# Turning the gathered token rows of units 11 to 31 by block-exchanging DMAs and 32x32 VectorE transposes instead of TensorE

### Which function is being tuned?

```python
h = _layernorm(x) * (1 + cb) + sb                      # x: 4 x 2048 x 256
probs = transpose(softmax(einsum('ntd,de->nte', h, gate_w)), (0, 2, 1))
g, m = top_k(probs, k)                                 # k = 512 tokens per expert and batch
xin = vmap(lambda xb, mb: xb[mb])(h, m)                # gather
h1 = gelu(einsum('nekd,edf->nekf', xin, w1))
y = g[..., None] * einsum('nekf,efd->nekd', h1, w2)
out = zeros(...).at[flat_idx].add(y)                   # scatter-add
x = x + gb * out.astype(bfloat16)
```

### What was edited?

From unit 11 (`CROSS`, the first unit of the ninth weight load) on, TensorE no longer turns the rows. SyncE instead issues 16 SBUF-to-SBUF transfers per unit that bring the four groups of 32 tokens and the four groups of 64 channels of `rows_in` into each other's place in a new tile `rows_q`; each transfer has 32 x 4 pieces of 64 floats. VectorE then transposes the 32x32 squares of `rows_q` into `xf`, after `lo` of block 4 of the unit before. ScalarE's modulation reads `xf` instead of PSUM. Channels come out in another order over the partitions, so the first weights of loads 8 and up are fetched in four transfers by a permuted view, and the modulation columns are brought into that order by 16 small transfers early in the kernel. `rows_q` takes the place of one of the two `res_t` tiles, so that six buffers for `load_x1` become five. The exchanges stand in SyncE's program between the other transfers (`exchange_until(u)` issues those of all units up to u+1 that are still outstanding). Four unused semaphores are dropped.

```diff
         w_raw = sbk("w_raw", [P, 4 * H])
         w1_raw = w_raw[:, 0:KD * H].rearrange("p (k h) -> p k h", k=KD)
         w2_raw = w_raw[:, KD * H:2 * KD * H].rearrange("p (k d) -> p k d", k=KH)
+        SQ = 32
+        NQ = P // SQ
         w1_v = w1.rearrange("e (k p) h -> e p k h", p=P)
+        w1_q = w1.rearrange("e (i k a) h -> e i a k h", k=KD, a=SQ)
         w2_v = w2.rearrange("e (k p) d -> e p k d", p=P)
         scratch = sbk("scratch", [P, 4 * GB * D])
         slot_lo_f = sbk("slot_lo_f", [P, B, ST, E])
...
         FIRST_OF = [next(u for u in range(NU) if UNITS[u][0] == n) for n in range(NL)]
         LAST_OF = [max(u for u in range(NU) if UNITS[u][0] == n) for n in range(NL)]
 
+        CROSS_LOAD = E
+        CROSS = FIRST_OF[CROSS_LOAD]
         SPLIT_IN = [(None, None, 0, 0)] + [(LAST_OF[n - 2] + 1 if n > 1 else 0,) * 2 + (LAST_OF[n - 2] + 2 if n > 1 else 1,) * 2
                                            for n in range(1, NL)]
         assert all(SPLIT_IN[n][0] < FIRST_OF[n] and SPLIT_IN[n][2] <= FIRST_OF[n] for n in range(1, NL))
...
         place = [sbk(f"place{n}", [P, ST, P], BF16) for n in range(2)]
         lists = [sbk(f"lists{n}", [P, VALS, CT]) for n in range(2)]
         rows_in = [sbk("rows_in0", [P, CT, RW])]
-        sbk("apart_rows", [P, 24])
+        cb1_q = sbk("cb1_q", [P, B, KD])
+        sbc_q = sbk("sbc_q", [P, B, KD])
+        sbk("apart_rows", [P, 8])
         rows_in.append(sbk("rows_in1", [P, CT, RW]))
         warm = sbk("warm", [P, 1])
         decay = sbk("decay", [P, KD])
...
         f_g = sem("g_cur_ready")
         f_in = [sem(f"rows_gathered{n}") for n in range(2)]
         f_T = sem("rows_turned")
+        f_ex = sem("row_quarters_exchanged")
+        f_mod = sem("modulation_by_quarters")
         f_add = [sem(f"rows_added{b}") for b in range(B)]
         r_x1s = [sem(f"x1_stored{n}") for n in range(2)]
...
         rows_y = [sbf(f"rows_y{n}", [P, CT, D]) for n in range(2)]
         sbf("apart_w2", [P, 240])
         w2_s = [[sbf("w2_00", [P, KH, D], F32R)]]
-        res_own = [sbf(f"res_t{n}", [P, TT, D])[:] for n in range(2)]
+        res_own = [sbf("res_t0", [P, TT, D])[:]]
+        rows_q = sbf("rows_q", [P, CT, NQ, KD * SQ])
         w2_s[0].append(sbf("w2_01", [P, KH, D], F32R))
         sbf("apart_h", [P, 80])
         HF = 4
...
                     sp.dma_start(wmod_sb[:, :, first * D:(first + parts) * D],
                                  wmod[:, first * D:(first + parts) * D].rearrange("(k p) n -> p k n", p=P)).then_inc(s_wm[n], 16)
 
+                def load_w1(n):
+                    if n < CROSS_LOAD:
+                        sp.dma_start(w1_raw[:], w1_v[LOADS[n]]).then_inc(f_w1, 16)
+                    else:
+                        for i in range(NQ):
+                            sp.dma_start(w1_raw[i * SQ:(i + 1) * SQ], w1_q[LOADS[n], i]).then_inc(f_w1, 16)
+
+                def modulation_by_quarters():
+                    sp.wait_ge(s_kept, 4)
+                    for cols, quarters in ((cb1, cb1_q), (sbc, sbc_q)):
+                        for i in range(NQ):
+                            for k in range(KD):
+                                h, p = divmod(i * KD * SQ + k * SQ, P)
+                                sp.dma_start(quarters[i * SQ:(i + 1) * SQ, :, k], cols[p:p + SQ, :, h],
+                                             allow_slow_non_contiguous=True).then_inc(f_mod, 16)
+
+                crossed = [CROSS]
+
+                def exchange_until(u):
+                    while crossed[0] < NU and crossed[0] - 1 <= u:
+                        v = crossed[0]
+                        crossed[0] += 1
+                        sp.wait_ge(f_n, v + 1)
+                        sp.wait_ge(f_T, v)
+                        for g in range(NQ):
+                            for i in range(NQ):
+                                sp.dma_start(rows_q[i * SQ:(i + 1) * SQ, :, g, :],
+                                             rows_in[v % 2][g * SQ:(g + 1) * SQ, :, i * KD * SQ:(i + 1) * KD * SQ])\
+                                    .then_inc(f_ex, 16)
+
                 for k in range(KD):
                     sp.dma_start(cT[:, k, :], c[:, k * P:(k + 1) * P].rearrange("b p -> p b"),
                                  allow_slow_non_contiguous=True).then_inc(s_c, 16)
...
                         sp.wait_ge(s_lo, 1)
                         sp.dma_start(w1_raw[:], w1_v[0]).then_inc(f_first, 16)
                         sp.dma_start(w2_raw[:], w2_v[0]).then_inc(f_first, 16)
+                    if s == 4:
+                        modulation_by_quarters()
                     if 3 <= s < 3 + ZEROS:
                         if s == 3:
                             sp.wait_ge(s_one, 1)
...
                         store_probs(sp, 0)
                     if s == PAIR_AT + 3:
                         sp.wait_ge(f_ws, 2)
-                        sp.dma_start(w1_raw[:], w1_v[LOADS[1]]).then_inc(f_w1, 16)
+                        load_w1(1)
 
 
                 def load_acc(k):
...
 
                 for n in range(1, NL):
                     if n >= 2:
+                        exchange_until(SPLIT_IN[n - 1][1])
                         sp.wait_ge(f_ws, 4 * (n - 1) + 2)
-                        sp.dma_start(w1_raw[:], w1_v[LOADS[n]]).then_inc(f_w1, 16)
+                        load_w1(n)
+                    exchange_until(SPLIT_IN[n - 1][3])
                     sp.wait_ge(f_ws, 4 * (n - 1) + 4)
                     sp.dma_start(w2_raw[:], w2_v[LOADS[n]]).then_inc(f_w2, 16)
                     if n == 2:
...
 
                 for k in range(GB):
                     sp.wait_ge(o_out[k], 16)
+                exchange_until(SPLIT_IN[NL - 1][3])
                 sp.wait_ge(f_ws, 4 * NL)
                 for k in range(GB, GB + AHEAD_R):
                     load_x1(k)
+                exchange_until(DONE_IN[SUM_ORDER[1]] + 1)
                 for k in range(GB, GB + AHEAD_A):
                     load_acc(k)
                 for k in range(GB, NG):
+                    exchange_until(FINISH_IN[SUM_ORDER[k // GB]])
                     store(k)
                     if k + AHEAD_A < NG - GB:
                         load_acc(k + AHEAD_A)
...
 
                     b = UNITS[u][1]
                     act.wait_ge(f_T, u + 1)
+                    if u == CROSS:
+                        act.wait_ge(f_mod, 16 * 2 * NQ * KD)
                     if u >= 1:
                         act.wait_ge(f_x, u)
+                    from_, shift, by = (xf, sbc_q, cb1_q) if u >= CROSS else (turned_in(u), sbc, cb1)
                     for k in range(KD):
-                        ins = act.activation(xf[:, k, :], turned_in(u)[:, k, :], ACT.Identity, bias=sbc[:, b, k:k + 1],
-                                             scale=cb1[:, b, k:k + 1])
+                        ins = act.activation(xf[:, k, :], from_[:, k, :], ACT.Identity, bias=shift[:, b, k:k + 1],
+                                             scale=by[:, b, k:k + 1])
                     ins.then_inc(f_xf, 1)
                     act.wait_ge(f_xf, u + 1)
                     if u >= 1:
...
 
                     raw, parts, at = quarter_of(n % 2, q)
                     if n >= 1:
-                        act.wait_ge(f_w1 if q < 2 else f_w2, 16 * n)
+                        if q < 2:
+                            act.wait_ge(f_w1, 16 * (n + (NQ - 1) * max(n - CROSS_LOAD + 1, 0)))
+                        else:
+                            act.wait_ge(f_w2, 16 * n)
                     elif q == 0:
                         act.wait_ge(f_first, 32)
                         act.wait_ge(s_ga, 5 * B)
...
                     if u >= 1:
                         dve.wait_ge(f_H, KH * u)
                     dve.tensor_tensor(xT[1][:], xf[:], xT[0][:].bitcast(F32), ALU.subtract).then_inc(f_x, 1)
+
+                def turn_squares(u):
+
+                    dve.wait_ge(f_ex, 16 * NQ * NQ * (u - CROSS + 1))
+                    dve.wait_ge(f_x, u)
+                    dve.transpose(xf[:].rearrange("p k (t b) -> p t k b", b=SQ),
+                                  rows_q[:].rearrange("p c g (k a) -> p (c g) k a", a=SQ)).then_inc(f_T, 1)
 
                 def keep_gates(u):
...
                         if m == 6:
                             for w in work[3:]:
                                 split_lo(*w)
+                        if m == 4 and CROSS <= u + 1 < NU:
+                            turn_squares(u + 1)
                         if u == NU - 1 and m % 2 == 1:
                             direct(u - 1, m // 2)
                 for t in range(CT):
...
                         turn(u)
                     if u >= 1:
                         layer2(u - 1, between_tiles(u))
-                    if EARLY <= u < NU - 1:
+                    if EARLY <= u < CROSS - 1:
                         turn(u + 1)
                     if EARLY <= u < NU - LISTED:
                         make_list(pe, u + LISTED)
```

(2 more changed lines are left out.)

### What does the profiler show before the change?

One profiled execution on the slowest core, in us unless ns is written; L12 is line 12 of the kernel. 1 busy time (PEld: TensorE's weight loads), 2 busy tenths in 40 slices (PEclk: granted clock), 3 DMA queues, 4 the chain that ended last, 5 costly groups with the idle time before them and its releaser, 6 DMA issues.

```text
span 1068.8 us, 18744 instructions
## 1 busy us (share of the span) xinstructions
PE 1038.3 (97%) x6942; PEld 920.6 (86%) x6942; DVE 727.7 (68%) x1680; ACT 791.6 (74%) x1238; POOL 459.8 (43%) x422
## 2 busy tenths in 40 slices
PE   7989999999998999999999999999999999999998
PEld 6778888888877888899999999999999999998897
DVE  5588999998878888975445565455555544557746
ACT  3758888888577878777777776677777677777773
POOL 2034323323344444445554445554444555444474
PEclk8999999999999999999999999999999999999999
DMA  8065767443239454456333424545335344266863
GB/s 262 0 139 163 230 180 159 120 81 79 64 111 128 124 160 121 120 127 160 55 55 85 120 41 88 146 90 137 59 81 139 56 118 78 51 191 194 288 176 121
DMA packets 96891, 130.85 MB, mean 122 GB/s; under 512 B 17312, under 2 KB 82464, under 8 KB 95776
## 3 DMA queue, kind: packets, MB, share of 16 engines
q1 hardware_dynamic: 62960, 84.11, 25.0%
q0 software_dynamic: 33024, 44.75, 23.8%
q10 hardware_dynamic: 816, 0.79, 0.2%
HBM read 78.96 MB, written 42.27 MB: 113 GB/s over the span
## 4 chain that ended last, share of the span: by engine, by line
PE 81%; DVE 8%; ACT 6%; issue 4%; DMA 0%; POOL 0%; DVEq 0%; ACTq 0%; POOLq 0%
PE psum L1970 32%; PE psum L1940 29%; PE psum L1758 8%; PE psum L1866 4%; PE psum L1914 2%; PE psum L1777 2%; PE psum L1888 1%; DVE st L1244 1%; PE psum L431 1%; DVE w_raw L1497 1%; DVE hs L1308 1%; DVE hit L217 1%; PE psum L1811 1%; DVE x L1320 1%; ACT tx L1081 1%
## 5 line engine op out<-in xcount | busy, mean ns | idle before, releaser
L1970 PE MATMUL psum<-xT,w 128*128 128x512 f32 x1536 | 365.3, 395 | 1.8 <-DVE xT L1534 1.3
L1940 PE MATMUL psum<-w,hidT 128*128 128x256 f32 x3072 | 358.8, 277 | 1.3 <-DVE hidT L1547 1.3
L1940 PEld LDWEIGHTS psum<-w,hidT 128*128 128x128 f32 x3072 | 355.4, 188 | 3.7 <-DVE hidT L1547 1.7
L963 POOL DMA_INDIRECT ffn_rows<-rows_y,idx_cur x120 | 215.0, 1792 | 306.0 <-issue 248.3
L1970 PEld LDWEIGHTS psum<-xT,w 128*128 128x128 f32 x1536 | 284.3, 188 | 62.9 <-DVE xT L1534 1.7
L1547 DVE TENSOR_TENSOR hidT<-hf,hidT 128x512 fp32r<-128x512 f32 x256 | 176.0, 691 | 188.9 <-ACT hidT L1221 188.6
L1217 ACT ACTIVATE hf<-psum 128x512 f32<-128x512 f32 x256 | 152.9, 597 | 75.5 <-PE psum L1970 54.9
L453 POOL DMA_INDIRECT rows_in<-x_rows,idx_cur x128 | 131.4, 1027 | 85.9 <-DVE idx_cur L424 50.3
L1221 ACT ACTIVATE hidT<-hf 128x512 fp32r<-128x512 f32 x256 | 161.8, 632 | 8.2
L1119 ACT ACTIVATE rows_y<-psum,g_cur 128x256 f32<-128x256 f32 x124 | 51.9, 470 | 84.8 <-PE psum L1940 84.8
L413 DVE TENSOR_TENSOR place<-row_id,slot_u 128x1024 bf16<-128x1024 bf16 x64 | 76.3, 1222 | 1.1
(11 more groups left out here) (209 smaller groups left out, 1231.6 us busy)
## 6 DMA issues: line engine op xcount, KB each, us to landing
w_raw<-in_L_ffn_w SPq DMA_DIRECT2D x30, 1024.0 KB, 6.4
x_rows<-x SPq DMA_DIRECT2D x16, 516.0 KB, 4.0
x_buf<-in_L_attn_x SPq DMA_DIRECT2D x16, 512.0 KB, 6.1
ffn_rows<-scratch SPq DMA_DIRECT2D x8, 1024.0 KB, 8.0
x_buf<-bias_bc POOLq DMA_DIRECT2D x16, 512.0 KB, 7.7
scratch<-x_rows SPq DMA_DIRECT2D x12, 512.0 KB, 7.9
out_x<-scratch SPq DMA_DIRECT2D x12, 512.0 KB, 7.5
w_raw<-ffn_rows SPq DMA_DIRECT2D x12, 512.0 KB, 6.5
```

The source lines that it names most:

```text
L963: pool.indirect_dma_start(acc_dram[b], bass.IndirectOffsetOnAxis(ap=idx_cur[u % 4][:, t:t + 1], axis=0), rows_y[u % 2][:, t, :], None, com ...
L1940: ins = pe.matmul(y_tile(u, t), hidT[qs][:, k, t * P:(t + 1) * P], w2_s[n % 2][qm][:, k, :], start=(x_ == 0), stop=(x_ == len(terms) - 1))
L1970: ins = pe.matmul(h_bank(u, m), w1_s[n % 2][qs][:, k, m * P:(m + 1) * P], xT[qm][:, k, :], start=(x_ == 0), stop=(x_ == len(terms) - 1))
```

### How long did it take before?

| what | value |
|---|---|
| median of 3 runs | 1069.47 us (1069.01 to 1070.56) |
| the profiled execution's own time | 1070.55 us |
| its span | 1068.8 us |
| TensorE (matmul) busy | 1038.3 us, 97% |
| VectorE busy | 727.7 us, 68% |
| ScalarE busy | 791.6 us, 74% |
| GpSimd busy | 459.8 us, 43% |
| mean granted TensorE clock | 0.994 |
| chain of waits, shares of the span | PE 81%, DVE 8%, ACT 6%, issue 4% |

### What happened to the run time?

Change in run time: +2.8%.

| | before | after |
|---|---|---|
| median | 1070.01 us (1069.01 to 1070.97, 4 runs) | 1100.78 us (1092.88 to 1103.72, 4 runs) |
| the profiled execution's own time | 1070.55 us | 1103.72 us |
| its span | 1068.8 us | 1101.9 us |
| mean granted TensorE clock | 0.994 | 0.975 |

The ratio is 1.0278, 95% interval 1.0256 to 1.0299: the changed kernel is 2.8% slower.

The account below looks back on a forecast made before the run. TensorE was taken to bound the kernel where the change acts. 1069.5 - 21.8 (transposes removed) + 2.5 (exchanges mostly hidden) + 11 (last exchange's stall) = 1061 us, range 1048 to 1084.

Parts of the forecast that it names:

- What is taken from TensorE: Units that lose their turn: eight transposes keep TensorE busy 1.04 us; taking 21 of them away removes 21.8 us.
- The last exchange: Behind four accumulator loads on SyncE: issue ends near 1035, landing near 1041, unit 30's second layer stalls some 11 us.
- The length of an exchange: From normalised rows to landing: sixteen issues 7 us, packets at most 8.7 us, with landing and scatters 10 to 13 us.
- Mostly hidden, 2.5 us lost in all: Exchanges before the last: landing in 10 to 13 us against about 12.7 us available, they cost 2.5 us altogether.
- The named way to the other side: 256-byte packets take 100 ns or more, twenty units stall 1.5 us each: about 1089 us; slower by over 0.2%: 0.27.

### Why was the prediction wrong?

The forecast was 1061 us, faster; measured were 1100.78 us for 1070.01 before, slower by 2.8%. The main cause is the order of SyncE's program. The 16 transfers that exchange the rows of a unit (one expert on one batch's rows) occupy its queue for 10.6 us, and the transfers that sum up the output stood behind them. With those transfers put ahead of the exchange and of the second layer's weight load, nothing else changed, the kernel took 1078.93 us, 21.9 us less; with only the last exchange put ahead of the last accumulator loads 1088.66 us, 12.1 us less; with both 1068.05 us. (The gains are differences of medians; the changed kernel's own four runs spread over 11 us, those of the others over 2 to 5.)

- **What is taken from TensorE: the step right, its size too high.** 21 turns at 1.04 us were to be worth 21.8 us. An undisturbed unit fell from 23.27 to 22.41 us, so 21 units gave 18.1 us. The 1.04 us overlap with the neighbours: before, the next matmuls began at 783.86 us, 0.87 us after the first transpose at 782.99.
- **The last exchange: right in its path, and near in size by luck.** It was forecast to wait behind four accumulator loads and to stall TensorE for some 11 us in unit 30. TensorE waited 10.56 us there. But its issue was put at 7 us and took 10.5, and its landing was put 6 us behind the issue and was seen at most 1.6 us behind it (1060.44 to 1062.05 us); the two errors nearly cancel. With the lower clock the unit took 12.4 us longer than before. The edit that moves this exchange alone shortened the unit by 10.2 us.
- **The length of an exchange: one term missed, the sum held.** Sixteen issues were priced at 7 us, from four large loads that took 1.75 us. They took 10.6 us. From normalised rows to VectorE's turn it was 12.9 us in a unit where nothing else was late (unit 24) and 13.4 us in unit 21, for a forecast of 10 to 13. VectorE waited for an exchange in 15 units, 29.6 us in all and 17.0 us without the last one. It was largely hidden all the same: where nothing else was late a unit lost at most 1.3 us by it (units 11 and 17).
- **"Mostly hidden, 2.5 us lost in all": the step that failed.** The exchange was judged only by when it lands, not by what it holds back in the queue it is issued from. In the units 12, 15, 18 and 21 the accumulator's load went out behind 16 exchange transfers and the second layer's weight load (829.61 us in unit 21, 10 us after its first layer's start; before, it went out at that start). ScalarE waited for it, VectorE for ScalarE, and TensorE up to 4.1 us for VectorE's `place` tile, from which the slot list is made. These four units took 13.4 us more than before, for 3.4 us less that were due.
- **The clock: not in the sum.** In the four units behind those, TensorE ran without a gap at a granted clock of 0.89 to 0.93; in unit 22 it stood at 0.50 (1.2 GHz) for some 4 us just after 4.9 us of idle time. These four took 5.6 us more than before, for 3.4 less. Where the transfers were put ahead, the idle time was gone and the clock of unit 22 read 1.00. So the idle time cost more than its length: 16.8 us above 22.4 in the four units, where TensorE waited 15.1 us for `place`, and 9 us more in the four behind.
- **The named way to the other side** (packets of 100 ns beside the scatters, each exchange late by 1.5 us) came near the time, 1089 us, by another mechanism. The packets were not that slow: by an estimate from the pages of the profile, the 51,024 added ones took 22 ns each of a DMA engine's time (25.0% of 16 engines over 1068.8 us before, 30.5% over 1101.9 us after). With a quarter of the bytes in the same 16 transfers the kernel still took 1093.27 us: three quarters of the bytes are worth some 7.5 us, of about 50 us that the ledger below counts as lost.

The ledger by unit, against before: 18.1 us gained; 25.8 us lost in and behind the units 12, 15, 18 and 21; 12.4 us in unit 30, which had no turn to lose; 7.5 us in the units 27 and 28 (54.9 us for 49.2, less 1.7 due); 3.9 us in single units, 3.4 of them in 11, 17 and 25, where VectorE waited 2.0 to 2.1 us for the exchange; 1.6 us ahead of the first stretch that lost its turn. Sum: 33.1 us, as the profiled spans differ. The 1.6 us vary from run to run: that point was reached at 528.2 us before, at 529.9 in the changed kernel, and at 527.1 to 529.0 in the other four, which have the same program up to there. Of the 7.5 us the trace shows the same pattern (VectorE 3.6 us behind ScalarE's rounding of an accumulator, TensorE 5.4 us behind `place`), in a stretch where the next exchange precedes the output's loads. That this order is its cause wasn't tried, nor was the buffer that the change takes from `load_x1`, and the loss stayed in the kernel with both edits (55.3 us for the two units).

What held the output's transfers was both the issuing and the waiting of one queue. In unit 21 SyncE first stood 10.0 us without issuing, 8.1 of them until ScalarE had normalised the rows, and then issued for 10.6 us. The edits move the transfers past both and so don't separate them. Against the kernel before, where they stood behind the wait for the second layer's weight load and left at 807.43 us, 0.1 us ahead of the first layer, the 10.3 us by which they became later are near the 10.6 us of issuing; that share is read from the traces, not from a run.

The Trainium skill, "DMA: Bandwidth & Descriptors", section "Anatomy of one DMA — SWDGE (gpsimd) path", states that DMA engines don't wait on semaphores and that any such wait sits on the issuing sequencer before dispatch. The traces agree for SyncE's queue: it stood still for 181.7 us from 540 us on, until ScalarE had normalised the rows to be exchanged. Its section "Issuing engines are not separate DMA queues" calls the time to initiate a DMA usually small relative to the DMA itself. For one exchange transfer of 32 KB, 0.60 us of issue stood beside at most 1.6 us from the end of issuing to the last landing in unit 30; for sixteen in a row the issue, 10.5 us, was the longer part, and the measurement decides.

### What carries over to other kernels?

Price a transfer twice: when it lands, and how long it occupies the queue that issues it; then read which transfers stand behind it in that queue and who waits for them. Many small transfers cost by their number: put what has a deadline ahead of them, or cut their number first. The Trainium skill, "DMA: Bandwidth & Descriptors", section "Rules for kernel authors", advises to coalesce small transfers, since under 64 KB one pays mostly overhead; the 32 KB exchanges here agree, 10.72 us of issue with a quarter of the bytes for 10.63 us with all. The wait that stands ahead of a transfer holds back what is behind it in the queue, too. And where TensorE is the bound at full clock, add to a new idle stretch what the lower clock takes behind it: here four units with 2.0 to 4.9 us of idle time each cost 9 us more in all in the four units behind them.

### What did the runs show of the hardware?

- Issuing a transfer on SyncE took 0.602 us (median of 336) for 32 KB in 128 pieces of 256 bytes, 0.591 us for a mix with mostly a quarter of that; four loads of 512 KB together took 1.75 us before. The issue time did not follow the bytes. Sixteen in a row took 10.3 to 12.2 us with all bytes.
- The change added 51,024 packets to SyncE's queue (43,008 of them the pieces of 336 exchange transfers), but its share of the DMA engines rose only from 25.0% to 30.5%, by an estimate from these shares 22 ns for each added packet of 256 bytes or less, where the queue's mean was 68 ns before.
- VectorE's transpose of 128x1024 floats in 32x32 squares took 1.245 us, close to its 1.22 us for a subtraction of that size.
- TensorE's granted clock was 0.50 from 848 to 852 us, after 4.9 us of idle time in the ten before, and 1.00 again from 854 us on.
